# Softmax from score rows, turned exponentials and one stage order per engine in an attention and expert block

### What is the reference?

```python
def attention(h):                      # R = 64, one softmax for all 16 heads
    latent = h @ W_basis.T
    v = h @ W_v.T + b_v
    scores = latent @ latent.T / sqrt(R)          # causal, per sequence
    att = softmax(where(causal, scores, -inf))
    return (att @ v) @ W_o.T + b_o

def experts(h):                        # 64 experts, hidden size 88, 8 chosen per token
    scores = sigmoid(h @ gate_w.T)
    choice = scores + gate_bias        # the 4 best of 8 groups by their two best, then the 8 best
    rw = scores of the chosen / their sum * 2.5, else 0
    return sum_e rw[:, e] * (silu(h @ Wg[e].T) * (h @ Wu[e].T)) @ Wd[e].T + shared expert

x = x + layernorm(attention(layernorm(x)))
x = x + layernorm(experts(layernorm(x)))
```

### What was edited?

The scores are no longer computed with keys on the partitions. ScalarE takes the exponential of each score row, with the row maximum as its bias (the scale of the scores moves into one latent factor); TensorE transposes the exponentials in turns of up to four tiles (new stage T), and ScalarE and VectorE copy them out in turn. The attention is not divided by the row sum: the bias goes into the values, and the layer norm that follows uses an epsilon multiplied by the squared row sum. ScalarE does nearly all scalings of the norms, by a scale and a shift that GpSimd prepares with two more small operations for each norm; GpSimd adds x to the normed attention. The routing weights are transposed once, as high and low part, and a product with a selection matrix spreads them (stage N). The small weights are loaded from ScalarE's queue, the first quad of x in four loads. Each engine has a list of stages of its own; the buffers that shared one arena are separate.

```diff
-        ORDER = [stage(name) for name in (
-            "S0 P0 S1 S2 Q0 P1 A00 A01 A02 Q1 A03 V0 A10 M0 P2 B00 S3 B01 A11 Q2 B02 B03 V1 A12 "
-            "C00 A13 C01 M1 A20 P3 V2 B10 D0 Q3 B11 L0 V3 A21 B12 B13 A22 B14 B15 A23 B16 B17 X0 "
-            "M2 C10 A30 C11 D1 B20 Y0 B21 A31 X1 A32 B22 B23 C20 L1 E0 A33 F0 C21 Y1 M3 H0 R0 R1 "
...
+        PE_ORDER = stages(
+            "K0 P0 Q0 V0 P1 A00 A01 Q1 T00 T02 A02 A03 C00 C01 T04 T06 A10 A11 C02 C03 T10 V1 "
+            "T11 A12 A13 T12 P2 C10 T13 Q2 T14 C11 V2 T15 C12 P3 T16 T17 Q3 C13 A20 E0 A21 V3 "
+            "A22 T20 F0 A23 A30 T22 T24 C20 C21 T26 C22 C23 T30 A31 T31 A32 T32 T33 C30 E1 A33 "
...
+                sp.dma_start(x_sb[:, n, :], x_tiles[:, n, :]).then_inc(s_x0[n], 16)
...
-
+            def inv_sqrt(n, k, sums=None):
+
+                if sums is not None:
+                    q = sums
+                    pool.wait_ge(s_att, 2 * q + 2)
+                    total = att[:, q % 2, :, C]
+                    link(g.tensor_tensor(eps_sq[:], total, total, ALU.mult))
+                    link(g.tensor_scalar(eps_sq[:], eps_sq[:], EPS, None, ALU.mult))
                 if n:
                     pool.wait_ge(s_rstd, n)
                 pool.wait_ge(s_var, n + 1)
-                link(g.tensor_scalar(var_e[:], mv[:, k, :, 1], EPS, None, ALU.add))
-                g.tensor_tensor(rstd[:, k], var_e[:], minus_half[:], ALU.pow).then_inc(s_rstd, 1)
+                if sums is not None:
+                    link(g.tensor_tensor(var_e[:], mv[:, k, :, 1], eps_sq[:], ALU.add))
+                else:
+                    link(g.tensor_scalar(var_e[:], mv[:, k, :, 1], EPS, None, ALU.add))
+                link(g.tensor_tensor(rstd[:, k], var_e[:], minus_half[:], ALU.pow))
+                link(g.tensor_scalar(var_e[:], mv[:, k, :, 0], -1.0, None, ALU.mult))
+                g.tensor_tensor(shift[:, k], var_e[:], rstd[:, k], ALU.mult).then_inc(s_rstd, 1)
...
+            def bias_values(q):
+
+                pool.wait_ge(s_bias, 1)
+                pool.wait_ge(s_vb, q + 1)
+                own = vals[:, 4 * q:4 * q + 4, 0:C]
+                g.tensor_tensor(own, own, bo_sb[:, :].unsqueeze(1).to_broadcast([P, 4, C]),
+                                ALU.add).then_inc(s_v, 1)
+
+            def add_input(q):
+
+                pool.wait_ge(s_nat, q + 1)
+                own = slice(4 * q, 4 * q + 4)
+                g.tensor_tensor(x1_sb[:, own, :], x1_sb[:, own, :], x_sb[:, own, :],
+                                ALU.add).then_inc(s_x1, 1)
...
+            def keep_att(q, h):
+
+                act.wait_ge(s_pv, 4 * q + 2 * h + 2)
+                bank = ps[:, 7, :].rearrange("p (t c) -> p t c", t=2)
+                a.copy(att[:, q % 2, 2 * h:2 * h + 2, 0:C + 1],
+                       bank[:, :, 0:C + 1]).then_inc(s_att, 1)
+
+            def exp_rows_of(q, r):
+                k = 4 * q + r
+                act.wait_ge(s_max, k + 1)
+                if k >= 2:
+                    act.wait_ge(s_etp, turns_through(k - 2))
+                width = P * (4 * (q % QPB) + r + 1)
+                rows = ps[:, rows_bank(q, r):rows_bank(q, r) + 1 + q % QPB, :]
+                a.activation(exp_rows[:, r % 2, 0:width],
+                             rows.rearrange("p a b -> p (a b)")[:, 0:width], ACT.Exp,
+                             bias=neg_max[:, k:k + 1]).then_inc(s_exp, 1)
+
+            def keep_turn(q, n):
+
+                act.wait_ge(s_etp, TURNS.index((q, n)) + 1)
+                src, dst = turn_of(q, n)
+                if 4 * q + n // 2 >= 2:
+                    act.wait_ge(s_pv, 4 * q + n // 2 - 1)
+                a.copy(dst, src).then_inc(s_eta, 1)
...
-            def repeat_route(q, h):
...
+            def route_hi(q):
+
+                act.wait_ge(s_rtp, q + 1)
...
-                own = slice(E // 2 * h, E // 2 * h + E // 2)
-                a.copy(route_x[:, :, own, :],
-                       route[:, :, own].unsqueeze(3).to_broadcast([P, 4, E // 2, PACK])
-                       ).then_inc(s_rx, 1)
...
+                a.dma_start(wb_sb[:, R * half:R * half + R], w_basis_t).then_inc(s_wb, 16)
+            a.dma_start(wv_sb[:], w_v).then_inc(s_wvl, 16)
...
-            def divide(q, h):
-
-                dve.wait_ge(s_pv, 2 * q + h + 1)
-                bank = ps[:, 7, :].rearrange("p (t c) -> p t c", t=2)
-                inv = row_sum_inv[:, 4 * q + 2 * h:4 * q + 2 * h + 2]
-                link(v.reciprocal(inv, bank[:, :, C]))
-                for t in range(2):
-                    ins = v.scalar_tensor_tensor(
-                        out=att[:, q % 2, 2 * h + t, :], in0=bank[:, t, 0:C],
-                        scalar=inv[:, t:t + 1], in1=bo_sb[:], op0=ALU.mult, op1=ALU.add)
-                ins.then_inc(s_att, 1)
+            def keep_turn(q, n):
+
+                dve.wait_ge(s_etp, TURNS.index((q, n)) + 1)
+                src, dst = turn_of(q, n)
+                if 4 * q + n // 2 >= 2:
+                    dve.wait_ge(s_pv, 4 * q + n // 2 - 1)
+                v.tensor_copy(dst, src).then_inc(s_etd, 1)
...
-            def add_attention(q):
-
-                own = slice(4 * q, 4 * q + 4)
-                link(scale(NORMS.index(("D", q)), 2 + q % 2, lambda t: att[:, q % 2, t, :],
-                           lambda t: x1_sb[:, 4 * q + t, :]))
-                link(v.tensor_tensor(x1_sb[:, own, :], x1_sb[:, own, :], x_sb[:, own, :],
-                                     ALU.add))
-                statistics(2 + q % 2, lambda t: x1_sb[:, 4 * q + t, :])
...
+            def route_lo(q):
+                dve.wait_ge(s_rthi, q + 1)
+                low = route_t[E:P, :]
+                tt(low, ps[E:P, 1, :], low, ALU.subtract).then_inc(s_rt, 1)
...
-            def max_row(q, at):
-
-                bank1_free(at)
-                pe.wait_ge(s_max, 4 * q + 4)
-                for r in range(4):
-                    mm = t_.matmul(ps[:, 1, P * r:P * r + P],
-                                   neg_max[:, 4 * q + r:4 * q + r + 1].to_broadcast([P, P]),
-                                   ident[:], start=True, stop=True)
-                mm.then_inc(s_mrow, 1)
...
-            def score_cols(q, j):
-                base = (q // QPB) * seq
-                n = cols_before(q) + j
-                d = j - (keys_of(q) - 4)
-                lo = P * max(d, 0)
-                pe.wait_ge(s_mlo, q + 1)
-                if n >= 2:
-                    pe.wait_ge(s_exp, n - 1)
-                o = ps[:, 4 + n % 2, lo:512]
-                keys = lat_hl[:, base + P * j:base + P * j + P]
-                cols = slice(512 * q + lo, 512 * q + 512)
-                t_.matmul(o, keys, lat_hi[:, cols], start=True, stop=False)
-                t_.matmul(o, keys, lat_lo[:, cols], start=False, stop=False)
-                mm = t_.matmul(o, pick[:], neg_max_t[:, q % 2, lo:512], start=False, stop=True)
-                if d >= 0:
-                    mm = t_.matmul(ps[:, 4 + n % 2, lo:lo + P], ident_r[:], mask_cols,
-                                   start=False, stop=True, skip_group_check=True)
-                mm.then_inc(s_cols, 1)
-
-            def weigh_values(q, h, at):
+            def turn_exp(q, n, at):
+
+                k = 4 * q + n // 2
+                m = TURNS.index((q, n))
+                pe.wait_ge(s_exp, k + 1)
+                if turn_bank(q, n) == 0:
+                    bank0_free(at)
+                elif m == 0:
+                    pe.wait_ge(s_bias, 1)
+                else:
+                    wait_turn(*TURNS[m - 2])
+                first = 4 * (n % 2)
+                tiles = range(first, min(first + 4, k % (4 * QPB) + 1))
+                for j in tiles:
+                    mm = t_.transpose(ps[:, turn_bank(q, n), P * (j - first):P * (j - first) + P],
+                                      exp_rows[:, k % 2, P * j:P * j + P], ident[:])
+                mm.then_inc(s_etp, 1)
...
+            def weigh_values(q, r, at):
                 pe.wait_ge(s_v, q + 1)
-                pe.wait_ge(s_exp, cols_before(q) + keys_of(q))
-                bank7_free(at)
-                for r in (2 * h, 2 * h + 1):
-                    i = keys_of(q) - 4 + r
-                    for j in range(i + 1):
-                        mm = t_.matmul(ps[:, 7, 256 * (r % 2):256 * (r % 2) + C + 1],
-                                       exp_t[:, q % 2, j, P * r:P * r + P],
-                                       vals[:, (q // QPB) * TPB + j, 0:C + 1], start=(j == 0),
-                                       stop=(j == i))
+                k = 4 * q + r
+                pe.wait_ge(s_eta, turns_through(k, True))
+                if turns_through(k, False):
+                    pe.wait_ge(s_etd, turns_through(k, False))
+                if r % 2 == 0:
+                    bank7_free(at)
+                i = keys_of(q) - 4 + r
+                for j in range(i + 1):
+                    mm = t_.matmul(ps[:, 7, 256 * (r % 2):256 * (r % 2) + C + 1],
```

(152 more changed lines are left out.)

246 lines of the change are left out of this document (132 added, 114 removed), and 23 rows, old and new, of tables (ACT_ORDER, DVE_ORDER, ORDER, PE_ORDER).

### Where does the old version spend its time?

How to read it: one execution, slowest core, us unless ns; L and a number is a source line. 1 busy time by engine, 2 the same in 40 slices (tenths; PEclk the granted TensorE clock), 3 DMA queues, 4 the chain that set the end, 5 groups by cost and what they waited for, 6 DMA issues and landing times.

```text
span 534.1 us, 8247 instructions
## 1 busy us (share of the span) xinstructions
PE 477.3 (89%) x2172; PEld 373.6 (70%) x2172; DVE 377.5 (71%) x777; ACT 279.7 (52%) x510; POOL 365.5 (68%) x303
## 2 busy tenths in 40 slices
PE   2589788658998999999999999999999999997972
PEld 1478677446776777777777777777777777775851
DVE  3466678999766776776667767666677776666875
ACT  1235265747664555555555555555555555554540
POOL 4232572550446888898888888898888888896761
PEclk9999998969999999999999999999999999999995
DMA  7000010100000110000000010100001000100011
GB/s 182 0 2 1 1 32 0 31 1 0 1 1 16 29 31 15 31 15 29 29 15 29 15 29 15 29 23 21 29 15 29 15 29 15 29 0 2 0 39 39
DMA packets 12217, 11.58 MB, mean 22 GB/s; under 512 B 1654, under 2 KB 12198, under 8 KB 12198
## 3 DMA queue, kind: packets, MB, share of 16 engines
q1 hardware_dynamic: 12198, 11.35, 7.5%
HBM read 10.30 MB, written 1.05 MB: 21 GB/s over the span
## 4 chain that ended last, share of the span: by engine, by line
POOL 35%; issue 14%; DVE 12%; PE 9%; ACT 8%; POOLq 1%; ACTq 0%; DVEq 0%
POOL arena L418 28%; POOL w_lo L426 7%; ACT lat_hl L599 6%; DVE arena L808 5%; DVE lat_hi L816 3%; PE ps L1063 3%; PE ps L1065 3%; PE ps L1064 3%; DVE x_sb L685 1%; ACT arena L592 1%; PE ps L1055 1%; DVE stats L673 1%; ACT w_hi L586 1%; POOL rstd L408 1%; POOLq L412 1%
## 5 line engine op out<-in xcount | busy, mean ns | idle before, releaser
L418 POOL TENSOR_TENSOR arena<-arena 128x512 f32<-128x512 f32 x176 | 256.4, 1474 | 83.7 <-DVE arena L808 55.8
L816 DVE TENSOR_TENSOR lat_hi<-arena,lat_hl 128x512 fp32r<-128x512 f32 x184 | 173.7, 944 | 105.0 <-ACT lat_hl L599 92.2
L599 ACT CAST lat_hl<-arena 128x512 fp32r<-128x512 f32 x184 | 113.7, 618 | 160.0 <-POOL arena L418 151.3
L1063 PE MATMUL ps<-x_hi,w_hi 128*128 128x512 f32 x352 | 139.6, 397 | 5.5 <-POOL w_lo L426 3.7
L1065 PE MATMUL ps<-x_hi,w_lo 128*128 128x512 f32 x352 | 139.3, 396 | 0.0
L1064 PE MATMUL ps<-x_lo,w_hi 128*128 128x512 f32 x352 | 138.9, 395 | 0.0
L808 DVE TENSOR_TENSOR arena<-ps,route_w 128x512 f32<-128x512 f32 x176 | 119.4, 678 | 8.1 <-PE ps L1065 4.5
L592 ACT ACTIVATE arena<-ps 128x512 f32<-128x512 f32 (+1 forms) x184 | 109.4, 595 | 13.6 <-PE ps L1065 13.4
L1063 PEld LDWEIGHTS ps<-x_hi,w_hi 128*128 128x128 f32 x352 | 66.4, 189 | 21.2 <-POOL w_lo L426 4.9
L1064 PEld LDWEIGHTS ps<-x_lo,w_hi 128*128 128x128 f32 x352 | 66.5, 189 | 15.8
L1065 PEld LDWEIGHTS ps<-x_hi,w_lo 128*128 128x128 f32 x352 | 66.4, 189 | 15.1
(11 more groups left out here) (129 smaller groups left out, 411.5 us busy)
## 6 DMA issues: line engine op xcount, KB each, us to landing
w_raw<-in_w_experts SPq DMA_DIRECT2D x44, 192.0 KB, 2.4
x_sb<-in_x SPq DMA_DIRECT2D x4, 256.0 KB, 4.7
out<-x_sb SPq DMA_DIRECT2D x4, 256.0 KB, 2.3
sh_raw<-in_w_shared_up SPq DMA_DIRECT2D x2, 88.0 KB
sh_raw<-in_w_shared_down SPq DMA_DIRECT2D x2, 44.0 KB
wb_sb<-in_w_basis_t SPq DMA_DIRECT2D x2, 32.0 KB, 2.2
wv_sb<-in_w_v SPq DMA_DIRECT2D x1, 64.0 KB, 2.0
wo_sb<-in_w_o_t SPq DMA_DIRECT2D x1, 64.0 KB, 1.9
```

Source lines behind the costliest of these rows:

```text
L418: g.tensor_tensor(hid[:, k, :], gated[:, k, :], up_w[:, k, :], ALU.mult).then_inc(s_hid, 1)
L599: a.copy(hid_hi[:, k % DEEP, :], hid[:, k % 2, :]).then_inc(s_hhi, 1)
L816: v.tensor_tensor(hid_lo[:, k % DEEP, :], hid[:, k % 2, :], hid_hi[:, k % DEEP, :], ALU.subtract).then_inc(s_hlo, 1)
L1063: t_.matmul(out_, hi, mhi, start=start, stop=False)
```

### How fast was the old version?

| | us |
|---|---|
| three executions, median | 536.79 |
| lowest, highest | 534.66, 537.81 |
| the profiled execution | 535.89 |
| its span in the profile | 534.1 |

### What was predicted before the run?

The prediction took TensorE and VectorE to share the bound ahead of the expert loop, VectorE pacing the later half. Gains of 12, 7 and 3 us summed to 22 us, so 515 us, 8 times in 10 between 500 and 530.

### Faster or slower?

New time over old: 0.9725, so faster.

The changed kernel takes 520.87 us (median of 4 executions, 518.8 to 525.64) against 536.35 us before (4 executions, 534.66 to 537.81): 15.5 us less, a ratio of 0.9725 with a 95% interval of 0.9651 to 0.9799. The profiled execution is the slowest of the four, 525.64 us with a span of 523.8 us, and has a late fall of the clock that is shown further down; the other three took 518.8 to 521.55 us.

What follows compares the result with a forecast made beforehand.

Steps and rivals of the forecast that it cites:

- That TensorE is relieved of 22 us: Ahead of the loop: 31.1 us for the second score pass removed, 9.6 us of transposes added, routing 0.9 us less.
- That 7 to 12 us leave VectorE: Ahead of the loop: division (4.9 us) and attention scaling (5.1 us) go, some 4 us of copies come, norm scalings move off.
- That 15 us are gained up to 80 us and 7 us behind, where VectorE sets the pace: Ahead of the loop: 12 us before 80 us plus 3 us at the start, then 7 us after 80 us.
- That ScalarE has room for what it takes over: Ahead of the loop: ScalarE takes over norm scalings, being busy only 8.89 and 11.98 of 20 us in two stretches.
- That the loads over two queues bring 3 us at the start: At the kernel's start: splitting the loads over two queues gains 3 us.
- That the loop moves forward unchanged: Expert loop: what is saved ahead of it moves the loop forward unchanged.
- That waiting between rows might eat the gain (547 us): Attention, strongest contrary case: 16 rows each expose 2 us of waiting, 32 us more, 547 us; slower overall had 0.09.
- the sum of 22 us: Whole gain, all ahead of the loop: 12 us before 80 us, 7 us after it, 3 us at the start.

### Why was the prediction right, and where its sum was not?

The main cause of the 15.5 us: the part ahead of the expert loop became 18.2 us shorter (the loop's first product starts at 150.2 in place of 168.4 us); the tail then gave back some 2.5 us. Two things stand behind the 18.2 us. The chain from engine to engine has less work on VectorE and TensorE: with about this work left out of the kernel before, and less on ScalarE and GpSimd, its loop starts 13.3 us earlier and its time falls by some 10 to 11 us. And TensorE's new list leaves fewer of the first expert steps behind the last routing weights: from their copy to the loop it is 10.7 us in place of 17.8. The routing itself ends 2.2 us later than in that cut kernel, which may be the time of the steps that were moved ahead of it: 13.3 - 2.2 + 7.1 = 18.2 us. The second part is read from the traces and the lists; the new TensorE list was not run by itself.

The prediction, 515 us and faster, had the place and the direction; that its sum came near is partly luck. The kernels that were run show the parts (marks in us of one profiled execution each, the times are medians):

| kernel | attention ends | last routing weights copied | loop starts | time, us |
|---|---|---|---|---|
| before | 91.3 | 150.6 | 168.4 | 536.4 |
| before, TensorE products left out (19.9 us by their rows) | 88.7 | 148.0 | 165.8 | 530.9 |
| and 11 us of VectorE left out | 82.9 | 141.2 | 159.0 | 529.1 |
| and the norm scalings left out | 80.1 | 137.8 | 155.6 | 525.4 |
| and 5.2 us of VectorE left out | 80.5 | 137.3 | 155.1 | 525.5 |
| changed | 78.5 | 139.5 | 150.2 | 520.9 |
| changed, 22 us of TensorE put back | 91.6 | 153.0 | 163.7 | 534.6 |
| changed, 16.6 us of VectorE put back | 86.2 | 154.4 | 165.1 | 539.3 |

- *That TensorE is relieved of 22 us*: right as a sum of lines. The dropped lines held 43.4 us and the new ones hold 20.9, 22.5 us less. But these lines count overlapping products side by side, and the sum was taken as time, 12 us of it before 80 us, since TensorE was busy 19.36 of 20 us between 40 and 60 us. That was the step that failed: TensorE's busy time ahead of the loop fell by 8.6 us, and the engine alone was not the bound, busy for 58.55 of the first 80 us. In the kernel before, products of 19.9 us by their lines, some 11 us by their starts, brought 4.9 us when they alone were left out; in the profiled execution the granted clock ahead of the loop fell from 0.96 to 0.91, and the busy time by only 2.9 us. The Trainium skill says in "Perfetto Trace Analysis", section "Identifying the Most-Contended Engine", that the busy share of matmuls is not a good measure of how close TensorE is to its roofline, because they are pipelined. The trace agrees on the overlap, with groups that add up to 192.2 us in 128.8 us of busy time; no run here measures the distance to a roofline.
- *That 7 to 12 us leave VectorE*: too small. VectorE had 17.8 us less to do ahead of the loop (121.6 to 103.9). What this is worth is not one number. With 16.6 us of additions put back in front of the statistics of the norms, the changed kernel's loop started 14.8 us later and its time rose by 18.4 us. In the kernel before, 11 us left out on top of TensorE's cut moved the loop by 6.8 us from one profiled execution to the other, but the median time by 1.8 us.
- *That 15 us are gained up to 80 us and 7 us behind, where VectorE sets the pace*: near by place, with the end of the attention as the mark, but not by reason. The attention ends 12.8 us earlier, and 5.4 us are gained behind it. But from there to the last routing weights it took 61.0 us in place of 59.3, although VectorE had less to do; the gain lies between these weights and the loop, 7.1 us by fewer expert steps there and a shorter wait at the loop's first product (0.38 in place of 1.77 us). The prediction had nothing for that.
- *That ScalarE has room for what it takes over*: right, and the waits moved to it. It is busy 15.37 and 15.50 of 20 us in the two stretches that showed 8.89 and 11.98, and the listed waits of TensorE ahead of the loop that ScalarE ends come to some 16 of 30.0 us idle; before, VectorE ended some 20 of 39.6 us. The longest wait, for a load at the start, is there in both (8.7 and 8.3 us).
- *That the loads over two queues bring 3 us at the start*: the first transposes come 0.5 us earlier (9.75 to 9.26 us), the first score row 2.0 us (18.20 to 16.24). The predicted 3 us are half as much again.
- *That the loop moves forward unchanged*: right for the loop (299.35 and 299.13 us for 140 steps), wrong for the tail, which the prediction had at no price. With idle products put into TensorE's two waits for the last weights, and no fall of the clock there, it still took 68.8 in place of 66.3 us; 1.2 us of that are the two small operations on GpSimd that the new norm puts in front of the final scaling. The account is then -18.2 - 0.2 + 2.5 = -15.9 us, against -15.5 measured.
- *That waiting between rows might eat the gain (547 us)*: it did not. The listed waits of TensorE for exponentials ahead of the loop come to 3.8 us.

So the sum of 22 us came near the 18.2 us at the loop by terms that were wrong in both directions: too much for TensorE and the loads, too little work taken from VectorE, and nothing for the order behind the routing or for the tail.

### What carries over to other kernels?

Where two engines take turns at being nearly full in a stage, price a change by the chain that runs through both, not by the fuller one's busy time: relief of one engine alone can be lost again (here some 11 us of TensorE, with a lower clock, brought 4.9). Do not add up TensorE's rows by line: they overlap, and the engine's busy time in a window gives the size. Cheap probes give the price: leave the work out of the old kernel, and put idle work of the same busy time into the new one (here the 22 us put back raised it by twice what the change had taken away). Compare medians with it, since one profiled execution can be the fastest or the slowest of its kernel. And follow a changed helper to the end of the kernel: two operations that cost nothing in the overlapped part are paid in full in the last norms.

### What did the runs show of the hardware that was not expected?

- Less work for TensorE can lower its clock. With products of some 11 us left out ahead of the loop, the granted clock there was 0.91 in place of 0.96; when VectorE's work and the norm scalings were left out as well, it was 0.96 again. With more work on VectorE in the changed kernel it was 0.89 in place of 0.94. A granted clock of 0.50 is the lower of the engine's two levels, 1.2 GHz; 0.91 or 0.89 is the mean of a stretch with both levels in it.
- In the profile of the changed kernel the clock fell to that level for 10.24 us, 0.9 us behind one wait of 1.98 us in the tail; a second wait of 1.73 us lay within the fall. The same waits in the kernel before, 2.00 and 1.73 us, passed without a fall, and with idle products in them there was none. Executions of one kernel differ along with the clock: 525.64 us at a mean clock of 0.957, the other three 518.8 to 521.55 us at 0.964 to 0.967.
- A scaling with a scale and a shift of its own for each partition takes ScalarE 486 to 494 ns for 128 columns, where a plain copy of 128 columns takes 266 ns:

```profile
L594 ACT ACTIVATE xn<-x_sb,shift,rstd 128x128 f32<-128x128 f32 x28 | 11.5, 486 | 1.0 <-POOL shift L465 1.0
...
L594 ACT ACTIVATE x_sb<-att,shift,rstd 128x128 f32<-128x128 f32 x16 | 6.6, 494 | 0.0
...
L640 ACT COPY exp_t<-ps 128x128 f32<-128x128 f32 x2 | 0.5, 266 | 0.2 <-PE ps L1114 0.2
```

  The Trainium skill, "ScalarE: Activation LUTs", section "What ACT_TABLE_LOAD costs", states about 93 ns for each such operand, which makes 186 ns for two, an estimate from that figure; the trace agrees roughly, with 220 to 228 ns between operations that also read different buffers (x_sb or att, and ps). Neighbouring scalings overlap: 28 of them take 11.5 us, 411 ns each.
